# A forward transform on one NeuronCore: the fold over the width as 64-row, 32-column products, joined by products with an adding matrix

## The chip, the cores and the metric

One Trainium2 chip (trn2), of which the kernel uses one core. The metric is the device time of one execution in microseconds (us). Smaller is better. The kernel works in float32 throughout.

## What is computed

The input x has the shape (16, 256, 256, 32): 16 images, height, width, channels. Four layers follow one another, each of the form x + layer(groupnorm(x)). Layers 0 and 2 (a spline of every element, and a scan down the rows with a 5-tap convolution) are not touched. Layers 1 and 3 are spectral:

```
# layer 1
v = einsum('kn,bcxn->bcxk', DCT, v)      # over the width, 32 modes kept
v = rfft(v, axis=height)[:32]            # 32 modes kept
v = einsum('ijab,ejab->eiab', R, v)      # mixed over the channels
# back by the inverse transforms; relu(v + x @ W.T + b)

# layer 3
v = rfftn(x, axes=(1, 2))[:, :16, :16]   # 16 x 16 modes kept
v = einsum('bijc,coij->bijo', v, kernel)
# back by irfftn; gelu(v + x @ W + b)
```

The change is in the forward transform of both. Of the width transform 32 numbers are needed per row of an image and channel: 32 DCT modes in layer 1, 16 cosine and 16 sine sums in layer 3.

## The kernel before, in words

The 16 images are worked in 8 pairs, whose two images (e = 0, 1) lie in SBUF as X: partition (q, c) with q of 4 and c of 32 channels, and 16384 columns per image. Two loops over the pairs, with the scan between them, call `forward` 8 times for layer 1 and 8 times for layer 3: 16 calls. In layer 3 SyncE fetches the pair's data in 16 pieces of 1 MB during the call, and the first work on each piece waits for its semaphore.

`forward(p, layer)` (L563 to L692) has three stages, written out by hand for each engine.

**Stage 1, transposes and the fold over the width (L599 to L640).** 64 tiles of 512 columns in 16 groups of 4. `T(g)` (L612) transposes the four tiles of a group on TensorE, 4 transposes of 128x128 each, into PSUM banks 0 to 5 in turn (TB = 6). ScalarE copies each bank into TURN[g % 2] (L679). `F(g)` (L624) folds the group: 8 products with 128 rows, 64 columns of stationary matrix (`dw`) and 256 moving columns; for each q of 4, one for either image e, which have the two column halves of the array and the two halves of the output partitions. The stationary columns of a q are 32 modes for each parity of the row, and the matrix of a parity is zero in the 64 rows that hold the other parity. Two groups share one PSUM bank (6 or 7), and ScalarE copies it to V1S every second group (L674, L685 for the last). TensorE's order is T(0), T(1), F(0), T(2), F(1) and so on to F(15). VectorE meanwhile takes statistics of X (L602), 64 instructions.

**Stage 2, 32 transposes (L642 to L647).** For each channel c one 128x128 transpose of a strided view of V1S (`"p (n c) -> p c n"`: every 32nd float) into PSUM, four to a bank. ScalarE and VectorE copy the even and the odd banks to SPEC_T (L689, L605). In all transposes of this kernel the data are the stationary operand and the identity is the moving one.

**Stage 3, the fold over the height (L648 to L665).** 128 products with 128 rows and 32 stationary columns (`tv`, a view of SPEC_T with every 128th float), in four column tiles at a time, 64 moving columns in layer 1 and 32 in layer 3; then ScalarE and VectorE take out the spectrum (L559, L561).

In the trace an ordinary float32 product is two instructions (a LDWEIGHTS and a MATMUL, both twice), a transpose is one of each. So F(g) shows 16 matmul records and T(g) 16.

`stand_alone(eng)` (L241) increments a semaphore that nobody waits for, as an instruction of its own.

The lines that the prediction also uses: L401, a product of two moving columns with a 128x128 matrix stored without gaps; L528, products of 128 rows and 32 columns in four column tiles, 512 moving columns; L844, products of 64 rows and 128 columns in two row tiles, 256 moving columns; L839, products of 128x128 with 512 moving columns; L825, products of 32 rows and 128 columns whose stationary matrix is again a view with every 32nd float; L779, the mixing.

Of the kernel before, what the change touches and what calls it, by code (L numbers as in the profile page):

```python
# [10 lines left out]
P = 128  # L11
# [3 lines left out]
def build_program(nc, x, grid, spline_w, r_pack, w1t, b1, w2, b2, k_pack, w3, b3,  # L15
                  c_ident, c_group, c_dw, c_fh1, c_fh3, c_dk, c_gh, out):
    F32 = mybir.dt.float32
    ALU = mybir.AluOpType
# [5 lines left out]
    Q = P // C  # L24
# [21 lines left out]
    with ctx:  # L46
        def sb(name, cols, rows=P):
            return ctx.enter_context(nc.sbuf_tensor(name, [rows, cols], F32))
# [21 lines left out]
        ktab = sb("spline_knots", 22)  # L70
        diag = sb("spline_weights", 12 * C)
        eye = sb("channel_eye", C)
        vms = sb("spectrum_stage", 1024)

        mv = sm[:, 0:4]
# [85 lines left out]
        with nc.Block() as block:  # L161
# [17 lines left out]
            @block.vector  # L179
            def _(eng):  # L180
                eng.wait_ge(c_loaded, 16 * (len(const_loads) + len(block_loads)))
                ch = Chain(eng, const_chain)
                V = nc.vector
                ch.link(V.tensor_scalar(bias_neg2[:, :], bias[2][:, :], -1.0, None, ALU.mult))
                ch.link(V.memset(amp, 0.0))

                ch.link(V.tensor_tensor(tmp8, knot[:, 4:12], knot[:, 0:8], ALU.subtract))
                ch.link(V.tensor_tensor(ws8, tmp8, wk, ALU.mult))
                for r in range(5):
                    first = True  # L190
                    for l in range(5):
                        if l == r:
                            continue
                        ch.link(V.tensor_tensor(prod8 if first else tmp8, knot[:, r:r + 8], knot[:, l:l + 8],
                                                ALU.subtract))
                        if not first:
                            ch.link(V.tensor_tensor(prod8, prod8, tmp8, ALU.mult))
                        first = False
                    ch.link(V.reciprocal(tmp8, prod8))
                    ch.link(V.tensor_tensor(prod8, tmp8, ws8, ALU.mult))  # L200
                    ch.link(V.tensor_tensor(amp[:, r:r + 8], amp[:, r:r + 8], prod8, ALU.add))

                ch.link(V.tensor_copy(at6, amp[:, 0:6]))
                for d, f in enumerate((1.0, -3.0, 3.0, -1.0)):
                    ch.link(V.reduce_sum(poly[:, d:d + 1], at6, AX.X))
                    ch.link(V.tensor_scalar(poly[:, d:d + 1], poly[:, d:d + 1], f, None, ALU.mult))
                    if d < 3:
                        ch.link(V.tensor_tensor(at6, at6, knot[:, 0:6], ALU.mult))
                ch.link(V.tensor_scalar(namp, amp, -1.0, None, ALU.mult))
                ch.link(V.tensor_tensor(amp_t, amp, knot, ALU.mult))  # L210
                ch.link(V.tensor_tensor(namp_t, namp, knot, ALU.mult))
                half, first, last = tmp8[:, 0:1], knot[:, 0:1], knot[:, 11:12]
                ch.link(V.tensor_scalar(half, poly[:, 2:3], 0.5, None, ALU.mult))
                ch.link(V.tensor_tensor(kappa, poly[:, 3:4], half, ALU.subtract))
                ch.link(V.tensor_tensor(prod8[:, 0:1], poly[:, 1:2], half, ALU.subtract))
                ch.link(V.memset(nplace, 0.0))
                ch.link(V.memset(lead, 0.0))
                ch.link(V.tensor_copy(bounds[:, 6:7], first))
                ch.link(V.tensor_copy(bounds[:, 7:8], last))
                for d, slots in enumerate(SLOTS):  # L220
                    for k, (kind, m) in enumerate(slots):
                        rows = slice(C * k, C * k + C)
                        t = slice(m, m + 1)
                        lo, hi = {"right": (knot[:, t], last), "left": (first, knot[:, t]),
                                  "square": (first, last), "shifted": (first, last)}[kind]
                        ch.link(V.tensor_copy(bounds[rows, d:d + 1], lo[rows, :]))
                        ch.link(V.tensor_copy(bounds[rows, 3 + d:4 + d], hi[rows, :]))
                        if kind in ("right", "left"):
                            ch.link(V.tensor_scalar(nplace[rows, d:d + 1], knot[rows, t], -1.0, None, ALU.mult))
                            one, two = (amp, namp_t) if kind == "right" else (namp, amp_t)  # L230
                            ch.link(V.tensor_copy(lead[rows, d:d + 1], one[rows, t]))
                            ch.link(V.tensor_copy(lead[rows, 3 + d:4 + d], two[rows, t]))
                        elif kind == "square":
                            ch.link(V.tensor_copy(lead[rows, d:d + 1], poly[rows, 0:1]))
                            ch.link(V.tensor_copy(lead[rows, 3 + d:4 + d], prod8[rows, 0:1]))
                        else:
                            ch.link(V.memset(nplace[rows, d:d + 1], 1.0))
                            ch.link(V.tensor_copy(lead[rows, 3 + d:4 + d], half[rows, :]))
# [294 lines left out]

        TURN = [ARENA[:, k * 2048:(k + 1) * 2048] for k in range(2)]
        SPEC_T = ARENA[:, 4096:8192]
        V1S = ARENA[:, 8192:12288]
        VM = ARENA[0:64, 12288:16384]
        WM = ARENA[64:96, 12288:16384]
        STAGE_B = ARENA[:, 8192:9216]
# [23 lines left out]
        def forward(p, layer):  # L563

            NG = 16
            NT4 = 4 * NG
            TB = 6
            KM = MODE_K[layer]
            use = p if layer == 1 else PAIRS + p
            turned, tilec = S("turned_back"), S("tile_copied")  # L570
# [13 lines left out]
            with nc.Block() as block:  # L584
# [26 lines left out]
                def _(eng):  # L611
# [10 lines left out]
                            last.then_inc(turned, 1)  # L622

                    def F(g):  # L624
                        eng.wait_ge(tilec, use * NT4 + 4 * g + 4)
                        if g >= 4:
                            eng.wait_ge(v_copied, use * (NG // 2) + g // 2 - 1)
                        rhs = TURN[g % 2].rearrange("p (e n f) -> p e n f", e=2, f=P)
                        o = PS[:, TB + g // 2 % 2, g % 2 * 256:g % 2 * 256 + 256]
                        for q in range(Q):  # L630
                            for e in range(2):
                                last = eng.matmul(o[64 * e:64 * e + 64, :], dw[:, q * 64:(q + 1) * 64],
                                                  rhs[:, e, :, q * C:(q + 1) * C], start=(q == 0), stop=(q == Q - 1))
                        last.then_inc(fold, 1)

                    T(0)
# [2 lines left out]
                        F(g - 1)  # L639
                    F(NG - 1)  # L640

                    v1 = V1S.rearrange("p (n c) -> p c n", c=C)  # L642
                    eng.wait_ge(v_copied, (use + 1) * (NG // 2))
                    for c in range(C):
                        last = eng.transpose(PS[:, c // 4, c % 4 * P:(c % 4 + 1) * P], v1[:, c, :], ident[:, :])
                        if c % 4 == 3:
                            last.then_inc(vturn, 1)  # L647
                    tv = SPEC_T.rearrange("p (c e r k) -> p e r k c", c=C, e=2, r=2)  # L648
                    per = KM // 4
                    eng.wait_ge(vt_a, (use + 1) * 4)  # L650
                    eng.wait_ge(vt_d, (use + 1) * 4)
# [14 lines left out]

                @block.scalar
                def _(eng):
                    for g in range(NG):
                        if g >= 2:  # L670
                            eng.wait_ge(fold, use * NG + g - 1)
                            if g % 2 == 1:
                                m = g // 2 - 1
                                eng.activation(V1S[:, m * CH:(m + 1) * CH], PS[:, TB + m % 2, :], ACT.Copy)\  # L674
                                   .then_inc(v_copied, 1)
                        for u in range(4):
                            t = 4 * g + u
                            eng.wait_ge(turned, use * NT4 + t + 1)
                            eng.activation(TURN[g % 2][:, u * CH:(u + 1) * CH], PS[:, t % TB, :], ACT.Copy)\  # L679
                               .then_inc(tilec, 1)  # L680
                    for g in range(NG, NG + 2):
                        m = NG // 2 - 1
                        if g % 2 == 1:
                            eng.wait_ge(fold, use * NG + NG)
                            eng.activation(V1S[:, m * CH:(m + 1) * CH], PS[:, TB + m % 2, :], ACT.Copy)\  # L685
                               .then_inc(v_copied, 1)
                    for b in range(0, 8, 2):
                        eng.wait_ge(vturn, use * 8 + b + 1)
                        eng.activation(SPEC_T[:, b * CH:(b + 1) * CH], PS[:, b, :], ACT.Copy).then_inc(vt_a, 1)  # L689
                    eng.wait_ge(hfold, use * 2 + 1)  # L690
                    for b in range(4):
                        spectrum_rows(eng, 0, b, layer)  # L692
# [467 lines left out]
```

## Time and profile before

| | |
|---|---|
| median of 3 runs | 9317.86 us (9293.23 to 9320.37) |
| the profiled execution | 9315.69 us, its span 9314.1 us |
| mean granted TensorE clock | 0.909 |
| PE (matmul) busy | 7547.6 us, 81% of the span |
| VectorE busy | 6456.3 us, 69% |
| ScalarE busy | 5532.2 us, 59% |
| first and last stage 1 | 527.8 us and 9051.3 us from the span's start |

Engines in the rows: PE is TensorE's matmuls, PEld its weight loads, DVE VectorE, ACT ScalarE, SP SyncE. "x16" is a count of instructions. In a row of the timeline the first number is the start in us from the span's start and the second the time until the end of the last instruction of the row; in brackets stands the idle time before it and what ended it. A granted clock of 1.00 is 2.4 GHz, of 0.50 it is 1.2 GHz.

### The profile page before, as it was taken

What the parts mean: (1) busy time and instruction counts of PE and PEld (TensorE: products, weight loads), DVE (VectorE), ACT (ScalarE), POOL (GpSimd) and SP (SyncE); (2) the same over time, 40 slices, a digit from 0 to 9 for tenths busy, and PEclk for the clock granted to TensorE, in tenths of its full rate; (3) what the DMA queues carried; (4) which work ended last, traced back from release to release, by engine and by line L of the source; (5) the groups of instructions that cost most, each with busy time, mean ns of one, the idle gap of its engine ahead of it and who ended that gap; (6) DMA issues with size and microseconds to landing.
All of it is one profiled execution on the core that took longest, in us unless ns stands there. A gap on an engine that the chain in (4) does not pass through costs nothing. (4 is left out here: it accounts for less than half of the span.)

```text
span 9314.1 us, 176409 instructions
## 1 busy us (share of the span) xinstructions
PE 7547.6 (81%) x65184; PEld 3617.8 (39%) x65184; DVE 6456.3 (69%) x9378; ACT 5532.2 (59%) x6368; POOL 620.5 (7%) x279
## 2 busy tenths in 40 slices
PE   5976986995897797697698699588888787778877
PEld 2243243243334224224324323333333555555555
DVE  6966976885896796696697688567766455555554
ACT  5943962981892693495297288177776444444444
POOL 0000000000000000000000000045554000000000
PEclk9988997997998898898899899799999898889988
DMA  6826844953871881783584485267777233444432
GB/s 193 213 69 215 217 113 157 227 124 138 235 172 59 267 207 48 243 216 86 194 222 116 158 225 138 115 226 249 245 244 250 105 108 116 155 155 154 145 132 105
DMA packets 751561, 1572.75 MB, mean 169 GB/s; under 512 B 59280, under 2 KB 322704, under 8 KB 715920
## 3 DMA queue, kind: packets, MB, share of 16 engines
q1 hardware_dynamic: 750736, 1561.70, 55.8%
q8 instruction: 524, 8.59, 0.4%
q14 instruction: 301, 2.47, 0.1%
HBM read 1024.60 MB, written 536.87 MB: 168 GB/s over the span
## 5 line engine op out<-in xcount | busy, mean ns | idle before, releaser
L511 ACT ACTIVATE arena<-arena,spline_knots 128x2048 f32<-128x2048 f32 x1536 | 2971.8, 1997 | 273.6 <-DVE arena L471 273.3
L528 PE MATMUL ps<-arena,spline_weights 128*32 128x512 f32 x24576 | 2746.3, 596 | 130.6 <-ACT arena L511 130.6
L471 DVE TENSOR_SCALAR arena<-arena,spline_knots 128x2048 f32<-128x2048 f32 x1536 | 2060.0, 1343 | 332.4 <-PE ps L528 181.9
L528 PEld LDWEIGHTS ps<-arena,spline_weights 128*32 128x32 f32 x24576 | 749.5, 111 | 2046.2 <-issue 1602.6
L1031 PE MATMUL ps<-images,w_taps 128*128 128x512 f32 x2048 | 943.5, 607 | 211.6 <-DVE images L1003 211.6
L1003 DVE SCALAR_TENSOR_TENSOR images<-ps,small,images 64x512 f32<-64x512 f32 x1024 | 767.9, 750 | 340.2 <-ACT images L956 194.3
L839 PE MATMUL ps<-images,wc_scaled 128*128 128x512 f32 x2048 | 962.2, 610 | 36.6 <-ACT arena L855 23.5
L602 DVE BATCH_NORM_STATS2 stats<-images 128x6 f32<-128x512 f32 x1024 | 615.5, 678 | 197.6 <-DMA images<-scanned 195.0
L679 ACT ACTIVATE arena<-ps 128x512 f32<-128x512 f32 x1024 | 532.4, 604 | 308.4 <-PE ps L620 308.2
L1031 PEld LDWEIGHTS ps<-images,w_taps 128*128 128x128 f32 x2048 | 367.0, 190 | 787.4 <-issue 666.8
L620 PE MATMUL ps<-ident,images 128*128 128x128 f32 x4096 | 524.6, 284 | 165.6 <-DMA images<-scanned 150.1
L270 PE MATMUL ps<-ident,arena 128*128 128x128 f32 x2048 | 336.1, 299 | 396.6 <-DMA arena<-in_x 380.1
L1018 POOL TENSOR_TENSOR images<-images 128x1024 f32<-128x1024 f32 x256 | 603.7, 2358 | 715.0 <-ACT images L975 715.0
L884 DVE TENSOR_TENSOR images<-images,arena 128x512 f32<-128x512 f32 x512 | 332.8, 717 | 406.5 <-ACT arena L861 406.5
L956 ACT ACTIVATE images<-images,row_shift,row_scale 128x256 f32<-128x256 f32 x1024 | 528.9, 590 | 109.2 <-DMA images<-mid 109.2
L291 DVE BATCH_NORM_STATS2 stats<-images x512 | 334.9, 690 | 346.0 <-ACT images L283 339.5
L520 PE MATMUL ps<-images,ident 128*32 128x512 f32 x4096 | 536.0, 599 | 44.4 <-PEq L332 44.4
L620 PEld LDWEIGHTS ps<-ident,images 128*128 128x128 f32 x4096 | 464.8, 145 | 264.1 <-DMA images<-scanned 155.5
L839 PEld LDWEIGHTS ps<-images,wc_scaled 128*128 128x128 f32 x2048 | 368.3, 190 | 501.7 <-issue 406.3
L412 ACT ACTIVATE small<-small 128x2 f32<-128x2 f32 x32 | 6.5, 203 | 937.2 <-DVE small L359 937.2
L861 ACT ACTIVATE arena<-ps,small 128x512 f32<-128x512 f32 x512 | 310.4, 689 | 411.5 <-PE ps L844 411.5
L346 POOL MEMSET arena<- 128x1024 f32 x16 | 15.2, 952 | 7796.8 <-POOLq L584 7796.8
(118 smaller groups left out, 7278.7 us busy)
## 6 DMA issues: line engine op xcount, KB each, us to landing
arena<-turned_x SPq DMA_DIRECT2D x2048, 256.0 KB, 4.8
arena<-in_x SPq DMA_DIRECT2D x512, 256.0 KB, 4.4
turned_x<-images SPq DMA_DIRECT2D x128, 1024.0 KB, 7.4
mid<-images SPq DMA_DIRECT2D x32, 4096.0 KB, 27.6
images<-mid SPq DMA_DIRECT2D x64, 2048.0 KB, 14.4
scanned<-images SPq DMA_DIRECT2D x64, 2048.0 KB, 7.6
images<-scanned SPq DMA_DIRECT2D x128, 1024.0 KB, 11.8
out<-arena SPq DMA_DIRECT2D x512, 256.0 KB, 3.4
```

The costliest lines, as they stand in the source:

```text
L471: eng.tensor_scalar(SQ[n % 4], U4[i % 3], ktab[:, at + d:at + d + 1], ktab[:, at + 3 + d:at + 4 + d], ALU.max, ALU.min).then_inc(clamped, 1)
L511: eng.activation(SQ[n % 4], SQ[n % 4], ACT.Square, bias=ktab[:, at + 8 + d:at + 9 + d]).then_inc(squared, 1)
L520: eng.matmul(PS[q * C:(q + 1) * C, i % 4 * 2 + 1, :], ident[:, q * C:(q + 1) * C], X[:, chunk(i)], start=True, stop=False)
L528: last = eng.matmul(PS[q * C:(q + 1) * C, i % 4 * 2 + part, :], diag[:, at:at + C], SQ[n % 4][:, q * SC:(q + 1) * SC], start=(d == 0 and p ...
L602: eng.bn_stats(stats[:, at * 6:at * 6 + 6], X[:, cols])
L620: last = eng.transpose(PS[:, t % TB, n * P:(n + 1) * P], X[:, cols][:, n * P:(n + 1) * P], ident[:, :])
L679: eng.activation(TURN[g % 2][:, u * CH:(u + 1) * CH], PS[:, t % TB, :], ACT.Copy)\
L839: eng.matmul(bank(n), wcs[:, e * P:(e + 1) * P], columns(n), start=True, stop=False)
L956: last = eng.activation(ROWS_Z[s % 2][:, b, :], ROWS_IN[s][:, b, :], ACT.Identity, bias=row_shift[:, b:b + 1], scale=row_scale[:, b:b + 1])
L1003: last = eng.scalar_tensor_tensor(ROWS_V[r % 2][half, imgs, upper:upper + J], product(g, r + 1, half), bias_neg2[half, :], ROWS_Z[s % 2][h ...
L1018: eng.tensor_tensor(xr, xr, ROWS_R[r % 4].rearrange("p (b j) -> p b j", b=B), ALU.add)\
L1031: last = eng.matmul(product(g, r), reads[d], ROWS_V[r % 2][:, g * IPG:(g + 1) * IPG, d:d + J], start=(d == 0), stop=(d == 1))
```

## The change

The fold uses products of 64 rows and 32 stationary columns, so that only the half of `dw` that is not zero is loaded. For each group there are 16 of them: two n, two images e, two halves, two parities. Parity gives the row half of the array and the PSUM bank, e and half give the column quarter; q = 2 half + n, so that each of the eight tiles sums only two of the four q (its half), and the sum over the halves is still to be made. The fold's result then takes two banks of 256 columns for each group (banks 4 to 7, two groups at a time), the transposed tiles have banks 0 to 3 (TB = 4), and ScalarE copies 512 columns for every group (16 copies in place of 8) into a V1S of twice the size. In place of 32 transposes stage 2 has 64 ordinary products: the same kind of strided 128x128 view of V1S is the stationary operand and `halves`, a 128x64 matrix of zeros and ones that adds the two halves, is the moving one. Output and order of the banks stay as they were, with the columns of a channel in another order, which `tv` follows.

```diff
+        halves = sb("half_sums", 64)
...
+                by_half = ident[:, :].rearrange("p (e h k) -> p h e k", e=2, h=2)
+                ch.link(V.tensor_tensor(halves[:, :].rearrange("p (e k) -> p e k", e=2), by_half[:, 0], by_half[:, 1],
+                                        ALU.add))
...
-        V1S = ARENA[:, 8192:12288]
+        V1S = ARENA[:, 8192:16384]
...
-            TB = 6
+            TB = 4
...
                     def F(g):
+
                         eng.wait_ge(tilec, use * NT4 + 4 * g + 4)
-                        if g >= 4:
-                            eng.wait_ge(v_copied, use * (NG // 2) + g // 2 - 1)
+                        if g >= 2:
+                            eng.wait_ge(v_copied, use * NG + g - 1)
+                        stand_alone(eng)
                         rhs = TURN[g % 2].rearrange("p (e n f) -> p e n f", e=2, f=P)
-                        o = PS[:, TB + g // 2 % 2, g % 2 * 256:g % 2 * 256 + 256]
-                        for q in range(Q):
+                        for n in range(2):
                             for e in range(2):
-                                last = eng.matmul(o[64 * e:64 * e + 64, :], dw[:, q * 64:(q + 1) * 64],
-                                                  rhs[:, e, :, q * C:(q + 1) * C], start=(q == 0), stop=(q == Q - 1))
+                                for half in range(2):
+                                    q = half * 2 + n
+                                    for par in range(2):
+                                        rows, at = slice(par * 64, par * 64 + 64), (e * 2 + half) * C
+                                        last = eng.matmul(PS[at:at + C, 4 + g % 2 * 2 + par, 0:256],
+                                                          dw[rows, q * 64 + par * 32:q * 64 + par * 32 + 32],
+                                                          rhs[rows, e, :, q * C:(q + 1) * C],
+                                                          start=(n == 0), stop=(n == 1))
                         last.then_inc(fold, 1)
...
-                    v1 = V1S.rearrange("p (n c) -> p c n", c=C)
-                    eng.wait_ge(v_copied, (use + 1) * (NG // 2))
+                    v1 = V1S.rearrange("p (r n c) -> p r c n", r=2, c=C)
+                    eng.wait_ge(v_copied, (use + 1) * NG)
                     for c in range(C):
-                        last = eng.transpose(PS[:, c // 4, c % 4 * P:(c % 4 + 1) * P], v1[:, c, :], ident[:, :])
+                        for par in range(2):
+                            at = c % 4 * P + par * 64
+                            last = eng.matmul(PS[:, c // 4, at:at + 64], v1[:, par, c, :], halves[:, :],
+                                              start=True, stop=True)
                         if c % 4 == 3:
                             last.then_inc(vturn, 1)
-                    tv = SPEC_T.rearrange("p (c e r k) -> p e r k c", c=C, e=2, r=2)
+                    tv = SPEC_T.rearrange("p (c r e k) -> p e r k c", c=C, e=2, r=2)
...
+                    def copy_fold(g):
+                        dst = V1S.rearrange("p (r n) -> p r n", r=2)[:, :, g * 256:(g + 1) * 256]
+                        eng.activation(dst, PS[:, 4 + g % 2 * 2:6 + g % 2 * 2, 0:256], ACT.Copy)\
+                           .then_inc(v_copied, 1)
+
                     for g in range(NG):
                         if g >= 2:
                             eng.wait_ge(fold, use * NG + g - 1)
-                            if g % 2 == 1:
-                                m = g // 2 - 1
-                                eng.activation(V1S[:, m * CH:(m + 1) * CH], PS[:, TB + m % 2, :], ACT.Copy)\
-                                   .then_inc(v_copied, 1)
+                            copy_fold(g - 2)
...
+                    for g in range(NG - 2, NG):
+                        eng.wait_ge(fold, use * NG + g + 1)
+                        copy_fold(g)
```

## Rows read from the trace of the kernel before

**Rows 1.** The page, part 1: busy time, share of the span, instructions of each engine.
```profile
PE 7547.6 (81%) x65184; PEld 3617.8 (39%) x65184; DVE 6456.3 (69%) x9378; ACT 5532.2 (59%) x6368; POOL 620.5 (7%) x279
```

**Rows 2.** Windows of the first call: stage 1, stage 2, stage 3, and after it.
```profile
527.80:588.50 60.70, 60.10 (x512) 44.68 (x512) 38.06 (x64) 37.53 (x72) 0.00 (x0) 1.00 0.01 1
588.50:592.50 4.00, 3.87 (x32) 3.68 (x32) 2.08 (x3) 2.28 (x5) 0.00 (x0) 1.00 0.02 4
593.30:599.00 5.70, 4.37 (x256) 4.12 (x256) 0.18 (x1) 3.37 (x9) 0.00 (x0) 1.00 0.01 3
601.00:612.00 11.00, 1.30 (x5) 1.13 (x5) 7.77 (x21) 0.94 (x3) 0.95 (x1) 0.52 0.46 167
```

**Rows 3.** Timeline inside stage 1 of the first call, one group after the other.
```profile
557.82 1.95 PE L632 MATMUL ps<-arena,w_forward 128*64 128x256 f32 x16
559.70 1.97 PE L620 MATMUL ps<-ident,images 128*128 128x128 f32 x16
559.81 0.60 ACT L674 ACTIVATE arena<-ps 128x512 f32<-128x512 f32 x1 [1.13 <-PE ps L632]
560.39 2.07 ACT L679 ACTIVATE arena<-ps 128x512 f32<-128x512 f32 x4
561.59 1.95 PE L632 MATMUL ps<-arena,w_forward 128*64 128x256 f32 x16
```

**Rows 4.** Timeline of the first call's end of stage 1, stage 2 and stage 3.
```profile
584.23 3.67 PE L632 MATMUL ps<-arena,w_forward 128*64 128x256 f32 x32
...
588.60 3.68 PEld L645 LDWEIGHTS ps<-ident,arena 128*128 128x128 f32 x32 [1.15 <-ACT arena L685]
588.60 3.87 PE L645 MATMUL ps<-ident,arena 128*128 128x128 f32 x32 [0.70 <-ACT arena L685]
592.51 0.69 DVE L605 COPY arena<-ps 128x512 f32<-128x512 f32 x1 [0.21 <-PE ps L645]
593.31 3.68 PEld L662 LDWEIGHTS ps<-h_forward,arena 128*32 128x32 f32 x236 [1.04 <-ACT arena L689]
```

**Rows 5.** Timelines at clock 1.00: four column tiles (L528), two row tiles (L844), none (L839).
```profile
523.53 2.32 PE L528 MATMUL ps<-arena,spline_weights 128*32 128x512 f32 x20
679.34 2.00 PE L844 MATMUL ps<-h_inverse,arena 64*128 64x256 f32 x16
681.26 3.71 PE L839 MATMUL ps<-images,wc_scaled 128*128 128x512 f32 x8
```

**Rows 6.** Weight loads by line: duration ns min/median/max, first and last start, forms.
```profile
L401 PEld LDWEIGHTS ps<-small,group x2: 186/188/189, 3860.6 to 3860.7; 128*128 128x128 f32 x2
L632 PEld LDWEIGHTS ps<-arena,w_forward x4096: 132/137/137, 531.4 to 9116.6; 128*64 128x64 f32 x196
L528 PEld LDWEIGHTS ps<-arena,spline_weights x24576: 106/110/178, 139.9 to 5766.8; 128*32 128x32 f32 x200
L620 PEld LDWEIGHTS ps<-ident,images x4096: 137/140/231, 527.8 to 9113.2; 128*128 128x128 f32 x196
L645 PEld LDWEIGHTS ps<-ident,arena x512: 186/194/207, 588.6 to 9121.3; 128*128 128x128 f32 x171
L662 PEld LDWEIGHTS ps<-h_forward,arena x4096: 131/149/160, 593.3 to 9127.7; 128*32 128x32 f32 x196
```

**Rows 7.** The same of L825, at granted clock 0.50.
```profile
L825 PEld LDWEIGHTS ps<-w_inverse,arena x64: 287/312/333, 657.5 to 664.1; 32*128 32x128 f32 x64
```

**Rows 8.** Timeline of the first call of layer 3: stage 1's first fold and its end.
```profile
7189.52 1.95 PE L632 MATMUL ps<-arena,w_forward 128*64 128x256 f32 x16
7221.38 4.84 DVE L602 BATCH_NORM_STATS2 stats<-images 128x6 f32<-128x512 f32 x8 [1.17 <-DMA images<-scanned]
7227.09 3.66 DVE L602 BATCH_NORM_STATS2 stats<-images 128x6 f32<-128x512 f32 x6 [0.87 <-DMA images<-scanned]
7242.35 3.67 PE L632 MATMUL ps<-arena,w_forward 128*64 128x256 f32 x32
```

**Rows 9.** Groups of instructions by line: a small VectorE sum among the constants.
```profile
L194 DVE TENSOR_TENSOR arena<-spline_coef 128x8 f32<-128x8 f32 x20 | 3.3, 167 | 0.7
```

More of the change, by code:

```diff
@@ L680, in _ @@
                                .then_inc(tilec, 1)
[L681 to L686, printed above, removed]
+                    for g in range(NG - 2, NG):
+                        eng.wait_ge(fold, use * NG + g + 1)
+                        copy_fold(g)
                     for b in range(0, 8, 2):
```

## The prediction, made before the changed kernel was run

> **What bounds the kernel now.** The busy list of the page comes first [rows 1]: TensorE is the fullest engine, but the share mixes stages, so each of the two stages that change is read by itself. The windows of the first call [rows 2] show stage 1 at 60.70 us with a matmul running for 60.10 of them, VectorE 38.06, ScalarE 37.53 and the clock at 1.00: TensorE sets its length. The timeline [rows 3] shows the cycle of a group: fold at 557.82, transposes at 559.70, next fold at 561.59. So fold and transposes take 1.88 and 1.89 us, together 3.77, and 16 groups 60.3. ScalarE needs 0.60 + 2.07 = 2.67 us in its longest group and waits for the rest; VectorE 38.06/16 = 2.4. Stage 2 is TensorE's too: 32 transposes in 3.87 us; the last bank's copy takes 0.69, and stage 3 starts 0.8 us after that copy starts [rows 4]. Both stages lie on the path of their call: stage 1, 2 and 3 follow each other, nothing of the next block runs beside them. A microsecond there, times 16 calls, is a microsecond of the total.
>
> **Stage 1, the fold.** Rows of two kinds say how tiles share the array. Four column tiles: 20 records of 512 columns take 2.32 us [rows 5]; less the last one's 0.59 that is four steps of 0.43, so four records start together. A product without tiles needs such a step for every record: 8 in 3.71, seven steps of about 0.43 [rows 5]. Two row tiles: 16 records of 256 columns in 2.00 us [rows 5], as the present fold with its two column tiles, 1.95 [rows 3]; the step of a pair is (3.67 - 1.95)/8 = 0.215 us [rows 3, 4]. No row shows row and column tiles at once. Between the bounds, eight records at a time and no better than two, I take eight, since both directions work fully when alone, the parities write different banks, and the loads of 32 columns are short. The new fold has 16 products, 32 records, hence four steps of 0.215 in place of eight: 1.88 - 0.86 = 1.02 us. The transposes stay, and so do the changes of shape between them, which are in the 1.88 and 1.89.
>
> What covers the rest: ScalarE now copies every group, 0.60 more in every second one, always 2.67 of a cycle of 1.89 + 1.02 = 2.91 us. It starts 0.11 after the transposes start [rows 3], so its slack is 2.91 - 2.67 = 0.24 us; it is next in line, and would cost the excess if it were slower. With four transpose banks T(g) waits for the copy of the tile four before, which lies in the previous group and is done 0.15 us before T(g) starts. VectorE's 2.4 fits. The additional semaphore instruction before each fold: an instruction that only waits is on no row. Bounds: nothing below, since it removes no work, and above the drain of the last transpose, 0.27 us (1.97 us less fifteen steps of 0.11) less the 0.11 it already takes: 0.16 x 256 = 41 us. I take 0, as the waits before it are met by then, and keep the 41 for the range.
>
> Layer 1 saves 16 x 0.86 = 13.8 us for a call. In layer 3 data arrive: VectorE's bursts of 8 start about 6.0 us apart, waiting for a DMA each time, the last at 7227.1 [rows 8]. That is 3.0 us for a group against 2.91, so the transfers become the bound. After 7227.1 there remain half a T, F(13), T(15), F(14), F(15) = 0.94 + 1.02 + 1.89 + 1.02 + 1.02 = 5.9, and 0.2 until the last result: 7233.2, against 7242.35 + 3.67 = 7246.0 now [rows 8]. It saves 12.8. Both layers: 8 x 13.8 + 8 x 12.8 = **213 us saved**.
>
> **Stage 2, the loads.** 64 products are 128 records where there were 32. Each has its own 128x128 load and only 64 moving columns. The moving part is short: 0.43 us for 512 columns [rows 5] is 54 ns for 64. So what does a load cost? From the durations [rows 6]: ordinary float32 loads of 32, 64 and 128 columns stored without gaps take at least 106, 132 and 186 ns, so 0.83 ns a column over a fixed 79, and 107 for 128 columns. A transpose's load without gaps takes 137: 58 over the 79, half as much. But the same transposed load from the view with every 32nd float (L645) takes 186, 107 over it: **the gaps double it**. Does that hold for ordinary products? L662 loads 32 columns with gaps, at least 131 against L528's 106 without: 52 over the 79 instead of 27, again double. So a load of 128 columns with gaps in an ordinary product should be 2 x 107 = 214 ns. At clock 0.50 a load of this kind takes 287 [rows 7], about 208 over the 79, so it would cost the same if the clock fell. Do loads hide behind the product before? L645 says yes: load 107 and 128 moving columns 107, and yet one starts every (3.68 - 0.19)/31 = 0.1125 us [rows 4], 5 ns over either. Then the record of the new stage costs 0.214 + 0.005 = 0.219. Stage 2: 128 x 0.219 = 28.0 us against 32 x 0.1125 = 3.6: **+24.4 us a call**, 390 in all. The copies of 0.6 and 0.7 per bank are far shorter than a bank's 3.5 us, and the tail after the last bank stays. The bounds of a record: 0.1125, if the gaps cost nothing extra, and 0.214 + 0.054 + 0.005 = 0.273, if load and product don't overlap. I take 0.219, as the two comparisons with and without gaps are nearest, the one of the same view and the one of ordinary products.
>
> The Trainium skill (TensorE: Matmul & The Clock Gate, section on LDWEIGHTS) gives the time of a load as its columns over 1.2 GHz, 107 ns for 128, whatever the rows. The rows without gaps agree (186 - 79); those with gaps don't. By the rule stage 2 would be some 14 us, an estimate from that page, and the change would come out slightly faster; this is the second rival below.
>
> **The rest.** One small addition among the constants: 0.17 us and its wait [rows 9], once. Stage 3 keeps its instructions and strides. Whether the clock still stands at 1.00 there, after 28 us in which products stream a quarter of the time, is open: it fell only after stage 3 [rows 2]. Bounds: nothing, or layer 1's 4.37 us once more [rows 2], 35 us in 8 calls. I take nothing. In layer 3 its 32 moving columns are shorter than the load.
>
> **Sum.** 390 - 213 = +177 us. Profiled execution 9315.7 + 177 = 9493; it lies 2 us under the median of the three runs, for which the forecast is **9495 us**.
>
> **Rivals.**
> 1. The eight tiles don't run together (each product waits in order behind its own second record, or row halves take turns). For it: no row combines the two directions. Against: both alone are complete. The fold stays at 1.88 and only stage 2 counts: 9318 + 390 = 9708. Chance 0.05.
> 2. It comes out faster: gaps cost an ordinary product nothing, the load is 107 ns. Place: stage 2, a record every 0.1125 us, 14.4 in place of 3.6 us a call, +173; with 213 saved the total is 9278. It decides below a record of (213/16 + 3.6)/128 = 0.132 us; above that the change is slower. For it: L825's load with gaps is no longer than two clock periods a column [rows 7]. Against: L662's 131 against 106, and L645's 186 against 137 at full clock. Chance 0.09.
> 3. Loads of the same rows don't hide behind the running product: 0.273 us a record, 34.9 us a stage, +31.3 x 16 - 213 = +288: 9606. Against: L645's 0.1125. Chance 0.04.
> 4. The fold isn't what sets stage 1 any more because ScalarE or the semaphore instruction is (cycle back to 3.0 to 3.2 us): +41 to +70, inside the upper part of the range; its chance is in the forecast's.
>
> **How the numbers follow.** My case has 0.80: stage 1 shorter by 13 to 14 us a call, stage 2 longer by 24. Its own upper bounds are 41 (semaphore) and 35 (clock), together 9571; with a record a few ns dearer, and up to rival 3's 9606 at the edge, I put the top at 9605. Below, the change of shape at each fold, 1.88 - 8 x 0.215 = 0.16 us, might vanish, 41 us, and the record be 0.214, 10 us: 9444, so 9440. What is left out is rival 2 (0.09), rival 1 (0.05) and part of 3: less than 2 in 10. About 0.3%, 28 us, is what a measurement of this kernel can tell from no change. Slower holds my case, 1 and 3: 0.89. Faster is rival 2, 0.08; the same, a record of 0.125 to 0.145, 0.03.
>
> **What would show it.** Right: fold starts 2.9 us apart in layer 1 with 32 records in about 1.0 us; stage 2 of 28 us with the load busy throughout and loads some 290 ns long; ScalarE's waits small; VectorE's bursts in layer 3 ending as now. Wrong: folds of 1.9 us (rival 1), loads of 190 ns and a stage 2 of 14 us (rival 2), starts 0.27 us apart (rival 3), a gap ahead of each fold (the semaphore instruction). If TensorE runs at 0.50 in stage 1, because it streams less there, every term of that stage is wrong.

## The result and the profile after

The changed kernel takes 9505.66 us (median of 4 runs, 9503.52 to 9511.0), the kernel before beside it 9319.03: a ratio of 1.0204, 95% interval 1.0187 to 1.0221. It is slower by 187 us. The forecast was 9495 us, in a range of 9440 to 9605.

The windows of the first call, which answer to [rows 2]: stage 1, stage 2 (its first bank, then the rest), stage 3, and the spectrum's last part. The columns are the window, its length, busy time and instructions of PE, PEld, DVE, ACT and POOL, then granted clock, DMA share and GB/s.

```profile
526.70:574.00 47.30, 46.68 (x768) 35.56 (x768) 38.06 (x64) 41.41 (x80) 0.00 (x0) 1.00 0.01 3
...
574.13:577.60 3.47, 3.47 (x16) 3.47 (x17) 0.00 (x0) 0.00 (x0) 0.00 (x0) 0.94 0.00 0
577.60:602.20 24.60, 24.59 (x114) 24.41 (x113) 2.08 (x3) 2.39 (x4) 0.00 (x0) 0.50 0.00 0
...
603.00:609.40 6.40, 6.27 (x256) 6.09 (x256) 0.02 (x1) 2.56 (x7) 0.00 (x0) 0.62 0.03 5
609.40:616.50 7.10, 0.00 (x0) 0.00 (x0) 6.67 (x16) 3.48 (x10) 0.00 (x0) 0.88 0.00 0
```

Stage 1 is 47 us where it was 61, still all TensorE. Stage 2 is 28 us where it was 4, and in it the clock falls to 0.50 after the first bank. The timeline shows one cycle of stage 1 [rows 3] and stage 2 with its neighbours [rows 4]; L641 is the new fold, L624 the transposes, L685 and L695 ScalarE's copies of fold and tiles, L658 the products with the adding matrix, L676 stage 3.

```profile
536.14 1.09 PE L641 MATMUL ps<-arena,w_forward 64*32 64x256 f32 x32
537.17 1.73 PEld L624 LDWEIGHTS ps<-ident,images 128*128 128x128 f32 x16 [0.41 <-ACT arena L695]
537.17 1.96 PE L624 MATMUL ps<-ident,images 128*128 128x128 f32 x16
537.35 0.60 ACT L685 ACTIVATE arena<-ps 128x512 f32<-128x512 f32 x1 [0.33 <-PE ps L641]
537.86 2.07 ACT L695 ACTIVATE arena<-ps 128x512 f32<-128x512 f32 x4
539.06 0.61 PEld L641 LDWEIGHTS ps<-arena,w_forward 64*32 64x32 f32 x32 [0.17 <-issue]
539.06 1.09 PE L641 MATMUL ps<-arena,w_forward 64*32 64x256 f32 x32
...
574.13 27.88 PEld L658 LDWEIGHTS ps<-half_sums,arena 128*128 128x128 f32 x128 [1.23 <-ACT arena L685]
574.13 28.06 PE L658 MATMUL ps<-half_sums,arena 128*128 128x64 f32 x128 [0.74 <-ACT arena L685]
...
602.23 0.69 DVE L609 COPY arena<-ps 128x512 f32<-128x512 f32 x1 [6.25 <-PE ps L658]
603.04 6.16 PEld L676 LDWEIGHTS ps<-h_forward,arena 128*32 128x32 f32 x256 [1.03 <-issue]
```

The fold is at 536.14, the transposes at 537.17, the next fold at 539.06: 1.03 and 1.89 us, a cycle of 2.92. ScalarE waits 0.33 us for every fold, so it is covered. From the start of stage 2 to the start of stage 3 there are 28.9 us, against 4.7 before: 24.2 more. The loads by line, which answer to [rows 6]:

```profile
L658 PEld LDWEIGHTS ps<-half_sums,arena x2048: 292/310/313, 574.1 to 9315.4; 128*128 128x128 f32 x187
...
L641 PEld LDWEIGHTS ps<-arena,w_forward x8192: 102/106/173, 530.3 to 9286.6; 64*32 64x32 f32 x200
```

No load of the new stage 2 takes less than 292 ns; the fold's are as short as the other loads of 32 columns.

The books: the mean over 8 calls of the time from the first transpose to the first record of stage 2 is 47.44 us in layer 1 (61.02 before) and 53.44 in layer 3 (66.48 before). That saves 8 x (13.58 + 13.04) = 213 us. Stage 2 costs 16 x 24.2 = 387, stage 3 some 5. Together +179, and the profiled executions differ by 191.7 (9507.4 - 9315.7). Most of the rest is in a part that wasn't touched, the first products of the inverse transform:

```profile
L852 PE MATMUL ps<-images,wc_scaled 128*128 128x512 f32 x2048 | 972.5, 616 | 37.6 <-ACT arena L868 37.6
```

In the kernel before the same line is L839 and busy for 962.2 us: 10 us less in all. The clock stands at 0.50 for a little longer there in some calls. This is not shown to be an effect of the new stage 2: in the run with the fold alone (below), whose stage 2 keeps a clock of 1.00, the same line is busy for as long.

```profile
L849 PE MATMUL ps<-images,wc_scaled 128*128 128x512 f32 x2048 | 975.3, 618 | 38.3 <-ACT arena L865 35.6 <-DVE arena L883 2.7
```

### The profile page after: what moved, and what is told of

Same layout as the page of the kernel before. It is cut to its first block and busy times, and to the rows that moved or that the text cites. A ratio compares the mean times of both kernels' runs of the same rounds, so it can differ in the third digit from the quotient of the medians.

```text
span 9505.7 us, 188122 instructions
## 1 busy us (share of the span) xinstructions
PE 7748.1 (82%) x70816; PEld 3879.8 (41%) x70816; DVE 6455.3 (68%) x9379; ACT 5604.8 (59%) x6496; POOL 620.5 (7%) x279
## 5 line engine op out<-in xcount | busy, mean ns | idle before, releaser
L624 PE MATMUL ps<-ident,images 128*128 128x128 f32 x4096 | 527.7, 284 | 164.1 <-DMA images<-scanned 148.5
L695 ACT ACTIVATE arena<-ps 128x512 f32<-128x512 f32 x1024 | 535.0, 606 | 118.9 <-PE ps L624 118.4
L624 PEld LDWEIGHTS ps<-ident,images 128*128 128x128 f32 x4096 | 465.0, 145 | 271.3 <-DMA images<-scanned 153.9
## 6 DMA issues: line engine op xcount, KB each, us to landing
images<-mid SPq DMA_DIRECT2D x64, 2048.0 KB, 14.3
```

The source lines that it names most:

```text
L624: last = eng.transpose(PS[:, t % TB, n * P:(n + 1) * P], X[:, cols][:, n * P:(n + 1) * P], ident[:, :])
```

## The experiments

The question was not whether stage 2 is long, but why. Gaps and a fallen clock both predict 214 ns for a load, and after the first bank the changed kernel has both. A second question was whether the saving of the fold can be had without the price. Each run stands beside the kernel before on its chip: 9303.94 us for one product for a transpose, every second float and two groups at a time, 9305.43 for the other four.

**The fold alone.**

```diff
                     for c in range(C):
-                        for par in range(2):
-                            at = c % 4 * P + par * 64
-                            last = eng.matmul(PS[:, c // 4, at:at + 64], v1[:, par, c, :], halves[:, :],
-                                              start=True, stop=True)
+                        last = eng.transpose(PS[:, c // 4, c % 4 * P:(c % 4 + 1) * P], v1[:, 0, c, :], ident[:, :])
```

> The changed kernel with its new fold, but stage 2 made of 32 transposes (128x128, the view with every 32nd float) of one parity's columns. The sum over the two halves and the other parity are left out. My theory: the eight tiles run together and the whole saving of stage 1 is seen, folds 2.92 us apart in layer 1, stage 2 back at about 3.9 us, so about 9318 - 213 = 9105 us. Rival (tiles take turns, or the saving of stage 1 is given back later by ScalarE or by the clock): above 9200 us, at worst 9318.

9099.53 us, ratio 0.978 (0.9763 to 0.9796): 206 us faster than before. The saving of stage 1 is whole, and the rival of tiles that take turns has fallen.

**The products alone.**

```diff
-                        last = eng.transpose(PS[:, c // 4, c % 4 * P:(c % 4 + 1) * P], v1[:, c, :], ident[:, :])
+                        for par in range(2):
+                            at = c % 4 * P + par * 64
+                            last = eng.matmul(PS[:, c // 4, at:at + 64], v1[:, c, :],
+                                              ident[:, par * 64:par * 64 + 64], start=True, stop=True)
```

> The kernel before, with its old fold, and in stage 2 in place of every transpose two ordinary products with 64 moving columns each, the two halves of the identity. My theory: 128 records of 0.219 us, stage 2 of 28.1 us, 24.4 us more a call, and stage 3 of layer 1 some 0.8 us longer because the clock has fallen, as in the changed kernel: 9318 + 390 + 7 = 9715 us. Rival (stage 2's length in the changed kernel comes from the larger V1S or the adding matrix, not from ordinary loads): clearly less, down to 9318 + 173 = 9491 us with records of 0.1125 us.

9702.5 us, ratio 1.0427 (1.0409 to 1.0444): +397. With -206 for the fold alone the two halves of the change add up to +191, the changed kernel's 187. Stage 2 is 28.07 us long in this run and 28.06 in the changed kernel, so neither the larger V1S nor the adding matrix has a part in it.

**Loads without gaps.** The changed kernel, with ScalarE putting V1S in order of the channels.

```diff
-                        dst = V1S.rearrange("p (r n) -> p r n", r=2)[:, :, g * 256:(g + 1) * 256]
-                        eng.activation(dst, PS[:, 4 + g % 2 * 2:6 + g % 2 * 2, 0:256], ACT.Copy)\
+                        dst = V1S.rearrange("p (r c n) -> p r c n", r=2, c=C)[:, :, :, g * 8:(g + 1) * 8]
+                        src = PS[:, 4 + g % 2 * 2:6 + g % 2 * 2, 0:256].rearrange("p r (n c) -> p r c n", c=C)
+                        eng.activation(dst, src, ACT.Copy)\
...
-                    v1 = V1S.rearrange("p (r n c) -> p r c n", r=2, c=C)
+                    v1 = V1S.rearrange("p (r c n) -> p r c n", r=2, c=C)
```

> The changed kernel with V1S stored by channel, so that the 128 columns of a load lie without gaps; ScalarE's copy of a fold reads PSUM in steps and writes groups of 8. Theory of the gaps: a load takes 186 ns, a record 0.1125 us at clock 1.00, stage 2 is 14.4 us in place of 28.1, so 9506 - 16 x 13.7 = 9287 us, faster than both kernels, if ScalarE's copy stays near 0.6 us; each 0.1 us that the copy takes above 0.85 adds 0.1 x 16 x 16 = 26 us. Theory of the clock: the 28 us come from a clock of 0.50 at two periods a column; if the clock falls here too the records stay at about 0.214 us in most of the stage and the time at about 9500 us.

9305.25 us, ratio 1.0002 (0.999 to 1.0013): the 187 us are gone, and the price of ordinary products for transposes eats the fold's saving. In the profiled execution all stages 1 together are 205 us shorter than before and all stages 2 are 181 us longer; the 24 us between them don't show in the medians, where the runs of this kernel lie up to 43 us apart. The copy still takes 0.60 us. Stage 2 of the first call, then windows of it in the first and in the fourteenth call (where it lasts from 8548.9 to 8574.4):

```profile
574.36 14.37 PEld L658 LDWEIGHTS ps<-half_sums,arena 128*128 128x128 f32 x128 [1.23 <-ACT arena L686]
```

```profile
574.00:588.60 14.60, 14.24 (x128) 14.24 (x128) 2.07 (x3) 2.70 (x5) 0.00 (x0) 1.00 0.00 0
...
8551.00:8575.00 24.00, 23.36 (x112) 23.17 (x111) 2.68 (x4) 2.35 (x4) 0.00 (x0) 0.51 0.00 1
...
8556.00:8566.00 10.00, 10.00 (x49) 10.00 (x49) 0.69 (x1) 1.19 (x2) 0.00 (x0) 0.50 0.01 2
```

A record takes (14.37 - 0.19)/127 = 0.112 us at clock 1.00. In 15 of the 16 calls stage 2 is 14.5 us. In one the clock fell, a record then takes 0.213 us, and the stage 25.4. So the clock is a price of its own: it costs loads without gaps 11 us a call, where it falls. That fits the scatter of this kernel's runs (9284.67 to 9327.78), if the number of such calls differs between executions; only one of them was traced. Loads with gaps don't pay it: in the changed kernel a record takes 0.217 us at clock 0.50.

**One product for a transpose.** The kernel before; half the records, twice the moving columns.

```diff
-                        last = eng.transpose(PS[:, c // 4, c % 4 * P:(c % 4 + 1) * P], v1[:, c, :], ident[:, :])
+                        last = eng.matmul(PS[:, c // 4, c % 4 * P:(c % 4 + 1) * P], v1[:, c, :], ident[:, :],
+                                          start=True, stop=True)
```

> The kernel before with every transpose of stage 2 made an ordinary product of the same view and the whole identity, 128 moving columns: 64 records, half of the run with products alone. Products stream about half the time here, so the clock may stay at 1.00, which parts the gaps from the clock. Theory of the gaps: 0.219 us a record at clock 1.00, stage 2 of 14.1 us, 9306 + 16 x 10.3 = 9470 us. Theory of the clock: at clock 1.00 a record takes 0.1125 us, stage 2 of 7.3 us, 9306 + 16 x 3.5 = 9362 us.

9468.34 us, ratio 1.0172 (1.0155 to 1.0189). The window of its first stage 2:

```profile
587.30:601.60 14.30, 14.30 (x64) 14.11 (x64) 2.08 (x3) 2.39 (x4) 0.00 (x0) 1.00 0.00 1
```

```profile
L645 PEld LDWEIGHTS ps<-ident,arena x1024: 292/313/315, 587.3 to 9280.7; 128*128 128x128 f32 x171
```

64 records in 14.3 us at a clock of 1.00: 0.22 us each, with loads of 292 ns or more. The stage is as long in all 16 calls, and the clock fell during only one of them (mean 0.88 there). This parts the two theories: at full clock the gaps alone make the load 214 ns long (292 less the 79 that the prediction takes off every load).

**Every second float.** The run with products alone, V1S spread so that a load's floats lie 8 bytes apart (ScalarE's copies take 1.07 us, covered but for the last).

```diff
+                        dst = V1S.rearrange("p (c n two) -> p two n c", c=C, two=2)[:, 0, m * 16:(m + 1) * 16]
+                        return eng.activation(dst, PS[:, TB + m % 2, :].rearrange("p (n c) -> p n c", c=C), ACT.Copy)
...
-                    v1 = V1S.rearrange("p (n c) -> p c n", c=C)
+                    v1 = V1S.rearrange("p (c n two) -> p two c n", c=C, two=2)[:, 0]
```

> The run with products alone (old fold, 64 products in stage 2), but V1S stored by channel with every second float used, so that a load's 128 columns lie 8 bytes apart in place of 128. If any gap doubles the load: records of 0.219 us, stage 2 of 28.1 us, 9700 us as with every 32nd float. If only wide gaps do: 0.1125 us, stage 2 of 14.5 us, 9306 + 16 x 10.7 + 0 = 9477 us.

9615.62 us, ratio 1.0346 (1.0316 to 1.0376), between both figures. The windows show why, a first call at clock 1.00 and a second at 0.51:

```profile
588.00:602.00 14.00, 14.00 (x121) 14.00 (x121) 2.08 (x3) 2.39 (x4) 0.00 (x0) 1.00 0.01 1
1351.00:1376.00 25.00, 24.12 (x137) 23.97 (x139) 2.77 (x4) 2.39 (x4) 0.00 (x0) 0.51 0.00 0
```

```profile
L647 PEld LDWEIGHTS ps<-ident,arena x2048: 193/197/336, 587.1 to 9415.0; 128*128 128x128 f32 x187
```

At full clock a load takes 193 ns, nearly the 186 of one without gaps, and a stage 2 is 15.3 us. In 8 of the 16 calls the clock falls, and it is 25 to 26; that is 82 of the 139 us by which the time lies above the lower figure. So at full clock every second float costs almost nothing and every 32nd doubles the load; where between 8 and 128 bytes it turns was not tried. My expectation had left the clock out.

**Nothing to add.** If the column quarters hold not the halves of q but two parts of the moving columns, every tile sums all four q, and stage 2 can stay what it was. First with the two halves of a group. The edit is shown against the changed kernel; the constant of layer 3 is put in order in the same way, and two groups again share the banks of the fold, which are copied every second group:

```diff
-                        for n in range(2):
+                        for q in range(Q):
                             for e in range(2):
-                                for half in range(2):
-                                    q = half * 2 + n
+                                for m in range(2):
                                     for par in range(2):
...
-                                                          rhs[rows, e, :, q * C:(q + 1) * C],
-                                                          start=(n == 0), stop=(n == 1))
+                                                          rhs[rows, e, m, :, q * C:(q + 1) * C],
+                                                          start=(q == 0), stop=(q == Q - 1))
...
-    fh1 = fh1.reshape(64, H // 2, 2).transpose(1, 2, 0).reshape(128, 128)
+    fh1 = fh1.reshape(64, 16, 2, 4, 2).transpose(4, 1, 3, 2, 0).reshape(128, 128)
```

> The fold with the same eight tiles, but the column quarters hold the two images and the two halves of the moving columns in place of the two halves of q: 32 products of 64 rows and 32 columns with 128 moving columns sum all four q, nothing is left to add, and stage 2 is the old one of 32 transposes; the rows of the constant for the height are put in the matching order. My theory: 64 records in eight steps of about 0.1125 us and 0.16 for the change of shape, a fold of 1.06 us against 1.03, stage 2 of 3.9 us: 9105 + 8 = about 9115 us, faster than both kernels by 2.2%. Rival (64 records and their loads can't be issued in 0.9 us, as stage 3 needs 0.0148 us a record): a fold of 64 x 0.0148 + 0.16 = 1.1 us or more, 9130 to 9200 us.

9178.88 us, ratio 0.9863 (0.9847 to 0.988): faster than both, but 64 us short of the figure. In layer 1 a fold takes 1.09 us, near the 1.06 forecast. The missing time is in layer 3, where stage 1 is some 10 us longer than in the fold alone, 78 us in 8 calls. TensorE's timeline in one of them, and the window from the second row on:

```profile
7368.24 1.16 PE L640 MATMUL ps<-arena,w_forward 64*32 64x128 f32 x64
7372.13 3.42 PE L624 MATMUL ps<-ident,images 128*128 128x128 f32 x16 [2.74 <-issue]
7375.48 1.27 PE L640 MATMUL ps<-arena,w_forward 64*32 64x128 f32 x64
...
7372.10:7375.50 3.40, 3.37 (x19) 3.04 (x18) 3.40 (x7) 1.79 (x3) 0.00 (x0) 0.53 1.10 349
```

TensorE stands still for 2.74 us and waits for no other engine and no image. It does so only while the image transfers run (349 GB/s in 7358 to 7377); in 7382 to 7397, when they are over, it is busy for all of 15.00 us. The 30 such stops of 0.1 us or more, all in layer 3, add up to 45 us. After a long one the clock is at 0.50 for a while: the 16 transposes of the second row take 3.42 us in place of 1.97. An estimate from the clock's record is 24 us for this in the 8 calls. Stops and clock together are 69 of the 78 us.

What the stops wait for can be read from a DMA queue that carries instructions in packets of 16 KB. One packet is on its way from 7369.58 to 7370.67; the row is that queue's in the window 7369.50 to 7370.70:

```profile
q8 instruction: 1, 0.02, 5.7%
```

TensorE goes on at 7372.13. Every one of the 30 stops ends 1.3 to 1.6 us after a packet of this queue has landed, though not every packet is followed by a stop. In the first stage 1 of layer 1, without image transfers, the packets start 3.9 to 6.0 us apart and TensorE never stops; in this call of layer 3 they start 6.5 to 7.2 us apart while the images arrive. So TensorE waits for its instructions, which come late beside the transfers.

**Two groups at a time.** The same with the two groups of a pair in the column quarters, so that the number of products is halved (against the kernel before):

```diff
+        TURN = [ARENA[:, at:at + 2048] for at in (0, 2048, 12288, 14336)]
...
+                                for odd in range(2):
+                                    rhs = TURN[(2 * m + odd) % 4].rearrange("p (e n f) -> p e n f", e=2, f=P)
...
+                    for m in range(1, NG // 2):
+                        T(2 * m)
+                        T(2 * m + 1)
+                        F(m - 1)
```

> The eight tiles with nothing left to add, as in the run of split rows, but the column quarters hold the two images and the two groups of a pair, with 256 moving columns, so that two groups have 16 products and 32 records in place of 64; four TURN buffers, one change of shape there and back for two groups, stage 2 the old 32 transposes. My theory: a fold of eight steps of 0.215 and 0.16 for two groups, 1.88 us, so 16 x 1.89 + 8 x 1.88 + 0.7 = 46.0 us for stage 1 in layer 1, and no gaps by late instructions in layer 3, where the run of split rows had gaps of 2.4 and 2.7 us: about 9100 - 16 x 1.2 = 9080 us. Rival for those gaps (they come from the eight tiles with all four q or from the transfers themselves, not from the count of instructions): layer 3 stays some 10 us a call longer and the time at 9160 to 9180 us.

9067.11 us, ratio 0.9741 (0.9725 to 0.9758): 2.6% faster than the kernel before and the fastest of all. One pair in layer 1:

```profile
543.65 1.96 PE L639 MATMUL ps<-arena,w_forward 64*32 64x256 f32 x64
545.54 3.71 PE L624 MATMUL ps<-ident,images 128*128 128x128 f32 x32
545.71 0.60 ACT L682 ACTIVATE arena<-ps 128x512 f32<-128x512 f32 x1 [0.99 <-PE ps L639]
546.23 4.03 ACT L692 ACTIVATE arena<-ps 128x512 f32<-128x512 f32 x8
549.18 1.96 PE L639 MATMUL ps<-arena,w_forward 64*32 64x256 f32 x64
```

A pair takes 5.53 us, against 2 x 2.92 in the changed kernel and 2 x 3.77 before. Stage 1 of the first call is 44.9 us, where 46.0 were forecast. This run has half the fold instructions under the same transfers, and no stop for instructions is left in layer 3; in the second call of layer 3, as above, TensorE waits after its start for transfers (0.4 and 1.2 us) and for ScalarE's copies (0.2 to 0.3 us). In layer 3 stage 1 is 54.3 us long on average, no shorter than the 54.0 of the fold alone: the gain over that run lies in layer 1.

## Why the prediction held, step by step

- **The fold.** Forecast 1.02 us with eight records at a time, measured 1.03, and 206 us (the fold alone) to 213 us (the stages' lengths) saved in all where 213 were forecast. The choice between the bounds (eight at a time, from rows that showed either direction alone) was right.
- **ScalarE, the four banks, the semaphore instruction.** Forecast at nothing: ScalarE waits 0.33 us for each fold, and the cycle is 2.92 us for a forecast of 2.91. The drain didn't come for which I kept up to 41 us (44, if its fifteen steps are taken as 0.1125 us each and not as 0.11).
- **Layer 3.** Forecast 12.8 us a call with the transfers as the bound, measured 13.0. But TensorE was hardly held by them: their last piece came 46.1 us after the first in the first call of layer 3, as before (46.4), and TensorE kept a cycle of 2.92 to 3.09 us. The step's figure held because the two bounds, 2.91 and 3.0 us a group, are so near to each other; that is luck as much as reading.
- **The load.** Forecast 0.219 us a record and +24.4 us a call, measured 28.06/128 = 0.219 and +24.2. The two comparisons that carried it (the same view in a transpose, a narrower view in an ordinary product) were confirmed at full clock by the run with one product. Of the loads in [rows 7] the last sixteen lie where the clock has risen to 1.00, but the shortest, 287 ns, occur at both levels, so the reading stands. The second rival put the kernel 40 us below the one before; even the run without gaps only equals it (9305.25 and 9305.43 us).
- **The clock: the step that failed, in a small term.** I took nothing for it. It fell to 0.50 inside stage 2 in the changed kernel, in all 16 calls. For the loads that cost nothing, as forecast: they take 214 ns either way. But stage 3 of layer 1 became 6.3 us long in the first call where it was 5.4, and 5 us longer over 8 calls, of the 35 that I had as a bound.

The rule of the Trainium skill (TensorE: Matmul & The Clock Gate, section on LDWEIGHTS) that a load takes its columns over 1.2 GHz, 107 ns for 128, agrees at clock 1.00 with the runs without gaps and with every second float (186 and 193 ns less the fixed 79: 107 and 114). For every 32nd float the runs show twice that, and at clock 0.50 a record takes 0.213 us even without gaps, so here the measurements decide.

## What to carry to other kernels

A float32 transpose on TensorE and an ordinary product of the same shape are not the same price: before saving moving columns, count the loads, at the layout that they read. If a faster fold leaves a sum to be made, look first for a split of the moving columns in place of a split of the sum; here it removed the second product and kept all of the gain. Put the order of the data into the copy out of PSUM, which cost ScalarE nothing at 8 floats in a row, and not into the load.

## What the runs showed of the hardware

- Loads of 128 columns in ordinary float32 products, at clock 1.00: 186 ns without gaps, 193 with every second float, 292 with every 32nd; a record each 0.112, 0.12 and 0.219 us.
- At clock 0.50 a record takes 0.213 us without gaps or with every second float, and 0.217 with every 32nd: there the gaps cost almost nothing. I had not expected that one and the same stage keeps 1.00 in 15 calls of 16, and in 8 of 16 with slightly longer loads.
- Tiles of 64 rows and 32 columns ran eight at a time at full speed: 32 records of 256 columns in 1.09 us.
- 160 instructions for a group (64 records of products and 16 of transposes, with a load each) went through in 2.98 us in layer 1, and with stops of up to 2.8 us while DMA moved 349 GB/s. Each stop ended 1.3 to 1.6 us after a 16 KB packet of the instruction queue had landed. With 96 instructions for a group, as in the changed kernel, two such stops are left in all its stages 1, of 0.15 and 0.48 us.
